# Counting products inside the next chunk's projections, first iterates of a Newton inversion taken in turn with evictions, and three half-precision copies moved from GpSimd to ScalarE

## The chip, the core and the metric

The kernel runs on one core of a Trainium2 chip. The metric is the device time of one execution in microseconds (us), as the median of three runs. A core has five engines that work from queues of their own and meet only at semaphores: TensorE (PE; its weight loads are PEld), VectorE (DVE), ScalarE (ACT), GpSimd (POOL) and SyncE (SP), which here only issues transfers.

## What is computed

A block of two parts on x of 4 batches x 2048 tokens x 256 features, after a layer norm. One part is a recurrence over tokens, with u the normalised key:

```
Q, K, V = xn @ Wq.T + bq, xn @ Wk.T + bk, xn @ Wv.T + bv      # H = 128
def step((A, M), (q, k, v)):                                  # A starts as I, M as 0
    u = k / (norm(k) + eps);  Au = A @ u;  denom = 1 + u . Au
    A = A - outer(Au, Au) / denom
    M = M + outer(v, (k . q) * Au / denom)
    o = M @ q
attn = O @ Wo.T + bo
```

The other part is a mixture of 8 experts: a softmax gate, the two best experts of each token, their outputs `xn @ We[e].T + be[e]` weighed by the two renormalised gates. The result is x + attn + experts.

## The kernel before

**Chunks.** The tokens are cut into K = 16 chunks of 128 per batch, for B = 4 batches at once. A before a chunk is the inverse of I plus the sum of u u^T over all earlier tokens; this *prefix* matrix is kept for each chunk in `GR[:, grp(k), 0:P]`, with u^T beside it in `GR[..., P:2P]`.

**Stage 1, projections (8 to about 159 us).** A loop over g = 0 to 17, written for each engine by hand. For chunk g TensorE transposes x of chunk g+1 (`x_transpose`), multiplies chunk g by the weights of q, k, v and the gate in four tiles t = 0 to 3 (`project_qkv`, into the two banks `qb` in turn), transposes u and q of chunk g-1 (`uq_transpose`) and adds its gram product to `psS` (`gram`). VectorE evicts the tiles (`keep_qkv(g, t)`), makes u (`pad_norms`, `make_u`) and takes the layer norm's statistics of chunk g+4 (`stats`). ScalarE normalises, takes the squares for the norms (`norms`), and keeps the transposes (`keep_uq`) and the prefix (`keep_prefix`, semaphore `prefix_kept`). x is loaded into a ring of three times four chunks.

**Choosing experts.** After each four chunks (a quarter q) VectorE ranks the gate's logits: `choose_first`, `choose_other` and `weights` in chunks 4, 8 and 12. A counting product, `count(q)` on TensorE (17 short matmuls into `psC`), gives each token its row in its expert's list; `places(q)` on VectorE turns it into addresses in chunks 5, 9 and 13. GpSimd scatters the tokens' rows by them (`send`, an indirect DMA of L744): 32 for each quarter, two quarters in stage 1 and two in stage 2. `rows_out[k]` counts the scatters that have landed; the ring's slots are loaded anew only after that (chunks 12 to 15 take the slots of 0 to 3), and the statistics of chunks 14 and 15 both wait for the load of the last.

**Stage 2, inversions (about 159 to 376 us).** NS = 8 slots s, each with a bank of PSUM, invert two prefixes in turn (n = 0: chunk s+1, n = 1: chunk s+8; slot 7 has chunks 0 and 15), then blocks of 64 (n = HALVES), by Newton iterations. One iteration is a product `T` (the matrix by the iterate `Xr`), its eviction to `Vr` by VectorE (L1389), a product `X` (L1711), and its eviction to `Xr` by ScalarE. The first products are in float16: `Sr` is the matrix cast to it (`stage_high`, L753) and `Sl` the rest (`stage_low`, L765), both on GpSimd for n = 0; for n = 1 ScalarE casts `Sr`. The first iterate (`first_x`, L1370 on VectorE) is a scaled identity minus the scaled matrix. After the iterations come `AU` (the inverse by u), `G` and `TR`, each with an eviction by ScalarE. The order of all this is a list `turns`, which a small planner (`turns_of`) computes from estimated costs; each engine walks through it in order, and `product_at`, `dve_at`, `act_at`, `pool_at` say for each step at which count of a semaphore (`product`, `by_dve`, `by_act`, `by_pool`) it is done. GpSimd walks through it too, with its scatters between, at the end clears `Sr` of each slot (L831), so that ScalarE can pack blocks of 64 into it (`pack_blocks`), and packs the float32 blocks itself.

**Stage 3 (376 us to the end)** loads the gathered rows, multiplies them by the experts' weights, factors the blocks and sums up.

The lines that set the seam between the first two stages are on GpSimd

```
pool.wait_ge(prefix_kept, K - 1)
for s in range(NS - 1):
    stage_high(s, 0)
...
for s in range(NS - 1):
    stage_low(s, 0)
```

and on VectorE

```
dve.wait_ge(prefix_kept, K - 1)
for s in range(NS - 1):
    first_x(s, 0)
```

Of the kernel before, what the change touches and what calls it, by code (L numbers as in the profile page):

```python
# [10 lines left out]
ALU = mybir.AluOpType  # L11
# [86 lines left out]
def build(nc, x, wqkvg, bias_row, we, be_bo, wo, out):  # L98
# [96 lines left out]

    STARTS = [1.0 * s for s in range(NS - 1)] + [28.0]
# [12 lines left out]
    for s in range(NS):  # L209
        if s < NS - 1:  # L210
            dve_at.add((s, 0, "I", 0))
    for step in ("R", "L"):
        for s in range(NS - 1):
            pool_at.add((s, 0, step, 0))
    for step in ("R", "L"):
        pool_at.add((NS - 1, 1, step, 0))
    for i, (s, n, step, it) in enumerate(turns):
        nit, low = nit_of(s, n), low_of(s, n)
# [38 lines left out]
    with ExitStack() as ctx:  # L257
# [427 lines left out]
        def _(pool):  # L685
# [69 lines left out]
            def stage_low(s, n):  # L755
                if n == HALVES or n == 1 and s < NS - 1:
# [55 lines left out]
            for s in range(NS - 1):  # L812
                stage_high(s, 0)
# [117 lines left out]
        def _(act):  # L931
# [56 lines left out]
            for g in range(K + 2):  # L988
# [14 lines left out]
                if g >= QK and g % QK == 0 and g < K:  # L1003
                    second_weight(g // QK - 1)
            def pack_blocks(s, to):
# [140 lines left out]
        def _(dve):  # L1146
# [122 lines left out]

            dve.wait_ge(consts_ready, 5)  # L1270
# [7 lines left out]
            for g in range(K + 2):  # L1278
# [51 lines left out]
            for k in range(QK, 2 * QK):  # L1330
                dve.wait_ge(rows_out[k], SENT)
            dve.wait_ge(consts_ready, CONSTS1)


# [24 lines left out]
            def bc_b(a):  # L1359
                return a[:].unsqueeze(1).broadcast_to([P, B, P])  # L1360

            def first_x(s, n):
                if n == HALVES:
                    dve.wait_ge(by_act, act_at.at[s, n, "R", 0])
                    start, scales, whole, first = start64, scales64, Sr[s][:], firstI64
                else:
                    k = chunk_of(s, n)
                    c = grade_of(k)
                    (start, scales), whole, first = grades[c], GR[:, grp(k), 0:P], firstI[c]
                v.scalar_tensor_tensor(Xr[s][:], whole, -X16 * scales[0] * start * start, bc_b(first),  # L1370
                                       ALU.mult, ALU.add).then_inc(by_dve, 1)

            dve.wait_ge(prefix_kept, K - 1)
# [615 lines left out]
```

## Time and profile before

| | |
|---|---|
| median of 3 runs | 758.23 us (754.97 to 760.22) |
| the profiled execution | 758.45 us, span 756.7 us |
| mean granted clock of TensorE | 0.971 |
| busy share: TensorE, VectorE, ScalarE, GpSimd | 92%, 70%, 55%, 55% |
| stage 1, stage 2, stage 3 | to 159, to 376, to 757 us |

The profile is one execution, and its own time is 758.45 us; what lies around its span is 1.75 us. Busy shares are means over stages with different limits. A timeline row gives the start, the time from the first start to the last end of what is merged in it, the engine, the line, the operation with tiles, how many, and in brackets the idle time of the engine ahead of it and what ended it. "issue" stands for idle time in which the engine waited for nothing that the profile shows.

### The profile page before, as it was taken

Reading aid. Unit: us, or ns where it says so; the run is one execution under the profiler, and the core shown is the slowest. Engines: PE = TensorE matmul, PEld = TensorE weight load, DVE = VectorE, ACT = ScalarE, POOL = GpSimd, SP = SyncE. Lnnn points to the kernel's source line nnn. Section 1 sums busy time; section 2 is a strip of 40 time slices with the busy share of each in tenths; the row PEclk is TensorE's granted clock in tenths of the full one; section 3 lists DMA queues with packets and bytes.
Section 4 is the critical chain, followed back from the end, with each engine's and each line's share of the span. In section 5 each row is a group of like instructions: output and inputs, shape, how many; then the busy total and the mean of one; then the engine's idle time right before and its main releaser. Section 6 shows DMA issues by size and latency. Waiting matters only on the chain.

```text
span 756.7 us, 16486 instructions
## 1 busy us (share of the span) xinstructions
PE 698.7 (92%) x5389; PEld 602.0 (80%) x5389; DVE 532.8 (70%) x1214; ACT 414.3 (55%) x962; POOL 413.4 (55%) x445
## 2 busy tenths in 40 slices
PE   6898898968999998899999999999899979999995
PEld 3566666647998898889787878788787858999995
DVE  4788878689566846986749975045359963588786
ACT  4668776737748853985025555544235625454441
POOL 4003777758788788800037777730137777443442
PEclk9999999989999999999969999999999989999999
DMA  9502664402222271000047766750038876799997
GB/s 290 214 28 70 181 177 141 142 21 77 105 83 77 93 202 58 1 2 2 2 122 209 201 200 202 199 157 0 15 96 263 252 222 215 219 307 305 297 298 241
DMA packets 96894, 113.24 MB, mean 150 GB/s; under 512 B 8908, under 2 KB 87352, under 8 KB 96568
## 3 DMA queue, kind: packets, MB, share of 16 engines
q1 hardware_dynamic: 83000, 74.43, 34.2%
q0 software_dynamic: 13824, 37.91, 13.9%
q8 instruction: 40, 0.66, 0.4%
q14 instruction: 30, 0.25, 0.1%
HBM read 59.71 MB, written 52.59 MB: 148 GB/s over the span
## 4 chain that ended last, share of the span: by engine, by line
PE 55%; DVE 26%; POOL 8%; issue 5%; ACT 3%; DMA 2%; SPq 0%; DVEq 0%; POOLq 0%; ACTq 0%
PE qb L1600 8%; DVE work L1470 6%; DVE prod L1467 6%; PE pYb L1778 4%; POOL rows L744 4%; PE pU L1916 3%; PE pP L1907 3%; PE bank L1749 3%; PE bank L1703 3%; PE bank L1711 2%; POOL rows L794 2%; PE pOT L1815 2%; DVE Vr L1389 2%; PE pP L1871 2%; PE pOT L1816 2%
## 5 line engine op out<-in xcount | busy, mean ns | idle before, releaser
L885 POOL DMA_INDIRECT ys<-xs x144 | 150.8, 1047 | 73.4 <-ACT xs L933 42.0
L744 POOL DMA_INDIRECT rows<-ring,place x128 | 126.1, 985 | 43.7 <-issue 42.4
L1778 PE MATMUL pYb<-we_sb,xsT 128*128 x576 | 144.4, 392 | 1.4 <-ACT xsT L933 1.0
L1778 PEld LDWEIGHTS pYb<-we_sb,xsT 128*128 128x128 f32 x576 | 103.4, 195 | 21.4 <-issue 9.4
L933 ACT ACTIVATE xs<-pYb,xs 128x256 f32<-128x256 f32 x144 | 60.4, 471 | 76.7 <-PE pYb L1778 76.7
L1600 PE MATMUL qb<-wq,qx 128*128 128x392 f32 x256 | 91.6, 507 | 5.6 <-DVE qkv L1187 5.6
L1389 DVE SCALAR_TENSOR_TENSOR Vr<-bank,twoI 128x512 f16<-128x512 f32 x123 | 75.1, 681 | 12.5 <-PE bank L1698 12.5
L1600 PEld LDWEIGHTS qb<-wq,qx 128*128 128x128 f32 x256 | 48.1, 196 | 40.0 <-issue 8.9
L933 ACT ACTIVATE xsT<-pYb 128x512 f32<-128x512 f32 x72 | 42.9, 597 | 56.9 <-PE pYb L1766 56.9
L917 POOL TENSOR_TENSOR xin<-xin,yin 128x1024 f32<-128x1024 f32 x16 | 39.0, 2440 | 59.3 <-DMA yin<-ys 59.2
L933 ACT ACTIVATE Xr<-bank 128x512 f16<-128x512 f32 x100 | 56.2, 606 | 15.5 <-PE bank L1711 13.7
L1711 PE MATMUL bank<-Vr,Xr 128*128 128x128 f16 x492 | 51.1, 225 | 6.9 <-DVE Vr L1389 6.9
L1698 PE MATMUL bank<-Xr,Sr 128*128 128x128 f16 x492 | 51.3, 226 | 5.2 <-ACT Xr L933 1.8
L1187 DVE TENSOR_TENSOR qkv<-qb,bias_bc 128x392 f32<-128x392 f32 x64 | 35.8, 562 | 22.1 <-PE qb L1600 21.5
L1470 DVE SCALAR_TENSOR_TENSOR work<-prod,RD,work 128x992 f32<-128x992 f32 (+30 forms) x62 | 46.6, 752 | 2.2
L1766 PE MATMUL pYb<-ident,xs 128*128 128x128 f32 x288 | 45.1, 282 | 1.2 <-DMA xs<-rows 1.2
L1467 DVE TENSOR_TENSOR prod<-work 128x992 f32<-128x992 f32 (+30 forms) x62 | 43.2, 696 | 2.2
L1698 PEld LDWEIGHTS bank<-Xr,Sr 128*128 128x128 f16 x492 | 34.8, 101 | 11.9 <-ACT Xr L933 5.5
L1711 PEld LDWEIGHTS bank<-Vr,Xr 128*128 128x128 f16 x492 | 36.0, 101 | 9.9 <-DVE Vr L1389 7.4
L1766 PEld LDWEIGHTS pYb<-ident,xs 128*128 128x128 f32 x288 | 36.7, 146 | 7.8 <-DMA xs<-rows 1.6
L1505 DVE TENSOR_TENSOR LT<-GR,RDall 32x128 f32 (+1 forms) x32 | 9.1, 285 | 44.8 <-ACT GR L933 44.3
L962 ACT ACTIVATE ksq<-qkv 128x128 bf16<-128x128 f32 x64 | 19.7, 316 | 36.8 <-DVE qkv L1187 36.7
(242 smaller groups left out, 1629.8 us busy)
## 6 DMA issues: line engine op xcount, KB each, us to landing
xs<-rows SPq DMA_DIRECT2D x144, 129.0 KB, 2.6
yin<-ys SPq DMA_DIRECT2D x32, 512.0 KB, 6.4
ring<-in_x SPq DMA_DIRECT2D x16, 512.0 KB, 8.7
xin<-in_x SPq DMA_DIRECT2D x16, 512.0 KB, 5.5
out<-obuf SPq DMA_DIRECT2D x16, 512.0 KB, 3.8
v_dram<-qkv SPq DMA_DIRECT2D x16, 256.0 KB, 2.6
GR<-v_dram SPq DMA_DIRECT2D x16, 256.0 KB
ys<-xs POOLq DMA_INDIRECT x144, 3.3
```

The costliest lines, as they stand in the source:

```text
L744: gp.indirect_dma_start(rows[r], bass.IndirectOffsetOnAxis(ap=place[:, q, r, t:t + 1], axis=0), ring[q % 3][:, t, columns(r)], None).then_ ...
L885: gp.indirect_dma_start(ys[r], bass.IndirectOffsetOnAxis(ap=xs[slot][:, t, id_of(r)].bitcast(I32), axis=0), xs[slot][:, t, x_of(r)], None) ...
L917: gp.tensor_tensor(xin[par][:], xin[par][:], yin0[par][:], ALU.add).then_inc(in_summed, 1)
L933: return nc.scalar.activation(o, i, ACT.Copy, scale=scale)
L1389: ins = v.scalar_tensor_tensor(o, pA[s][:], -1.0 / X16 if it < low else -1.0, bc_b(twoI), ALU.mult, ALU.add)
L1467: st.done(v.tensor_tensor(prod[:, 0:r], work[:, c:c + 1, :].broadcast_to([P, r, BLK]), work[:, c + 1:BLK, c:c + 1].broadcast_to([P, r, BLK ...
L1470: st.done(v.scalar_tensor_tensor(work[:, c + 1:BLK], prod[:, 0:r], RD[:, c:c + 1], work[:, c + 1:BLK], ALU.mult, ALU.subtract, reverse1=True))
L1600: ins = mm(qb[t % 2][:, 0:NQ], qx[g % 2][:, t, c], wq[:, c], start=(c == 0), stop=(c == DC - 1))
L1698: ins = mm(pA[s][:, b], Sr[s][:, b], Xr[s][:, b], start=True, stop=not both)
L1711: ins = mm(pA[s][:, b], x[:, b], vn[:, b], start=True, stop=not both)
L1766: ins = tr(pXs[n % 2][:, t, c], xs[slot][:, t, at + c * P:at + (c + 1) * P], ident[:])
L1778: ins = mm(pYs[n % 2][:, t], xsT[n % 2][:, t, c], we_sb[:, c, bass.ds(at, D)], start=(c == 0), stop=(c == DC - 1))
```

## The change

1. `count(0)`, `count(1)` and `count(2)` move from the end of chunks 4, 8 and 12 to between tiles 1 and 2 of the projections of chunks 5, 9 and 13. On VectorE `places` moves behind the eviction of tile 2 there.
2. The first iterates of slots 0 and 1 are made in chunk 15 of stage 1, ahead of the evictions of tiles 2 and 3, that of slot 2 at the end of stage 1, those of slots 3 to 6 one by one between the first evictions of stage 2. VectorE's wait for the second quarter's scatters (`rows_out[4]` to `[7]`; `Xr` lies on the ring's memory) moves with the first of them into chunk 15. Each waits for its own prefix alone.
3. The casts `Sr` of slots 2, 4 and 6 for n = 0 go from GpSimd to ScalarE, after its stage 1.

```
-    for s in range(NS):
-        if s < NS - 1:
+    firsts_at = {}
+    for s in range(NS - 1):
+        if s < EARLY_FIRSTS:                                   # 3
             dve_at.add((s, 0, "I", 0))
-    for step in ("R", "L"):
-        for s in range(NS - 1):
-            pool_at.add((s, 0, step, 0))
+        else:
+            firsts_at.setdefault(max(turns.index((s - 2, 0, "T", 0)), 0), []).append(s)
+        (act_at if s in ACT_HIGHS else pool_at).add((s, 0, "R", 0))   # (2, 4, 6)
+    for s in range(NS - 1):
+        pool_at.add((s, 0, "L", 0))
...
             for s in range(NS - 1):
-                stage_high(s, 0)
+                if s not in ACT_HIGHS:
+                    stage_high(s, 0)
...
+            for i in range(2):
+                act.wait_ge(qb_full[i], 2 * K)
+            for s in ACT_HIGHS:
+                act.wait_ge(prefix_kept, chunk_of(s, 0))
+                copy(Sr[s][:], GR[:, grp(chunk_of(s, 0)), 0:P]).then_inc(by_act, 1)
...
                 if 1 <= g < K + 1:
                     make_u(g - 1)
+                if g == K:
+                    first_x(2, 0)
                 if q >= 0 and g % QK == 0 and g < K:
                     choose_first(q)
+                if g == K - 1:
+                    for k in range(QK, 2 * QK):
+                        dve.wait_ge(rows_out[k], SENT)
+                    dve.wait_ge(consts_ready, CONSTS1)
+                    first_x(0, 0)
+                if g < K:
+                    keep_qkv(g, 2)
                 if q >= 0 and g % QK == 1 and g < K:
                     places(q)
-                if g < K:
-                    keep_qkv(g, 2)
+                if g == K - 1:
+                    first_x(1, 0)
...
-            dve.wait_ge(prefix_kept, K - 1)
-            for s in range(NS - 1):
-                first_x(s, 0)
...
             for i, (s, n, step, it) in enumerate(turns):
...
+                for q in firsts_at.get(i, ()):
+                    first_x(q, 0)
...
-                    project_qkv(g)
+                    project_qkv(g, 0, 2)
+                    if g > QK and g % QK == 1:
+                        count(g // QK - 1)
+                    project_qkv(g, 2, B)
...
-                if g >= QK and g % QK == 0 and g < K:
-                    count(g // QK - 1)
```

TensorE, end of chunk 4 and chunk 5 (`psS` is the gram product, `psC` the count, `tx` the transposes of x, `qb` the projections, two matmuls to a tile). Before:

```order
L1618 MATMUL psS<-qkv 128x128 x4
L1625 MATMUL psC<-chosen,before_me 128x256
L1626 MATMUL psC<-taken,ones 128x256
L1628 MATMUL psC<-chosen,ones 128x2x120
...
L1628 MATMUL psC<-chosen,ones 128x2x8
L1591 MATMUL tx<-ident,ring 128x128 x8
L1600 MATMUL qb<-wq,qx 128x392 x8
```

After:

```order
L1641 MATMUL psS<-qkv 128x128 x4
L1614 MATMUL tx<-ident,ring 128x128 x8
L1623 MATMUL qb<-wq,qx 128x392 x4
L1648 MATMUL psC<-chosen,before_me 128x256
L1649 MATMUL psC<-taken,ones 128x256
L1651 MATMUL psC<-chosen,ones 128x2x120
...
L1651 MATMUL psC<-chosen,ones 128x2x8
L1623 MATMUL qb<-wq,qx 128x392 x4
```

The 17 products of the count now stand behind the transposes and two of the four tiles of the next chunk; the same holds in chunks 9 and 13.

VectorE, from u of chunk 14 through chunk 15 to the first evictions of stage 2 (`qkv1` is chunk 15, the number behind `Xr` and `Vr` is the slot). Before:

```order
L1207 TENSOR_TENSOR qkv0<-qkv0,rn 128x4x128
L1187 TENSOR_TENSOR qkv1<-qb0,bias_bc 128x392
L1187 TENSOR_TENSOR qkv1<-qb1,bias_bc 128x392
...
L1207 TENSOR_TENSOR qkv1<-qkv1,rn 128x4x128
L1370 SCALAR_TENSOR_TENSOR Xr0<-GR,firstI0 128x512
...
L1370 SCALAR_TENSOR_TENSOR Xr6<-GR,firstI2 128x512
L1389 SCALAR_TENSOR_TENSOR Vr0<-bank0,twoI 128x512
L1389 SCALAR_TENSOR_TENSOR Vr1<-bank1,twoI 128x512
L1389 SCALAR_TENSOR_TENSOR Vr2<-bank4,twoI 128x512
```

After:

```order
L1226 TENSOR_TENSOR qkv0<-qkv0,rn 128x4x128
L1301 SCALAR_TENSOR_TENSOR Xr0<-GR,firstI0 128x512
L1206 TENSOR_TENSOR qkv1<-qb0,bias_bc 128x392
L1301 SCALAR_TENSOR_TENSOR Xr1<-GR,firstI1 128x512
L1206 TENSOR_TENSOR qkv1<-qb1,bias_bc 128x392
...
L1226 TENSOR_TENSOR qkv1<-qkv1,rn 128x4x128
L1301 SCALAR_TENSOR_TENSOR Xr2<-GR,firstI1 128x512
L1412 SCALAR_TENSOR_TENSOR Vr0<-bank0,twoI 128x512
L1301 SCALAR_TENSOR_TENSOR Xr3<-GR,firstI1 128x512
L1412 SCALAR_TENSOR_TENSOR Vr1<-bank1,twoI 128x512
L1301 SCALAR_TENSOR_TENSOR Xr4<-GR,firstI1 128x512
L1412 SCALAR_TENSOR_TENSOR Vr2<-bank4,twoI 128x512
```

Two first iterates stand among the evictions of chunk 15, one at its end, and the eviction of slot 0's first product now has three ahead of it instead of seven, with only one of them at the seam.

GpSimd, from the second quarter's scatters to the third's. Before:

```order
L744 DMA rows<-ring,place 67584x258 x32
L753 CAST Sr<-GR 128x512 x7
L765 TENSOR_TENSOR Sl<-GR,Sr 128x512 x7
L731 COPY ring<-token 128x16x2
L734 COPY ring<-weight 128x16x2
L744 DMA rows<-ring,place 67584x258 x32
```

After:

```order
L755 DMA rows<-ring,place 67584x258 x32
L764 CAST Sr<-GR 128x512 x4
L776 TENSOR_TENSOR Sl<-GR,Sr 128x512 x7
L742 COPY ring<-token 128x16x2
L745 COPY ring<-weight 128x16x2
L755 DMA rows<-ring,place 67584x258 x32
```

Three of seven casts are gone. ScalarE, from its last two evictions of stage 1 on, before:

```order
L933 ACTIVATE GR<-tu1 128x2x128
L933 ACTIVATE QT<-tu1 128x256
L933 ACTIVATE Xr0<-bank0 128x512
L933 ACTIVATE Xr1<-bank1 128x512
L933 ACTIVATE Xr2<-bank4 128x512
L933 ACTIVATE Xr0<-bank0 128x512
```

After:

```order
L945 ACTIVATE GR<-tu1 128x2x128
L945 ACTIVATE QT<-tu1 128x256
L945 ACTIVATE Sr2<-GR 128x512
L945 ACTIVATE Sr4<-GR 128x512
L945 ACTIVATE Sr6<-GR 128x512
L945 ACTIVATE Xr0<-bank0 128x512
L945 ACTIVATE Xr1<-bank1 128x512
```

The three casts stand ahead of its first eviction of an iterate.

## Rows read from the trace of the kernel before

**Rows 1.** The page, part 4: the chain that ended last, by engine.

```profile
PE 55%; DVE 26%; POOL 8%; issue 5%; ACT 3%; DMA 2%; SPq 0%; DVEq 0%; POOLq 0%; ACTq 0%
```

**Rows 2.** Waits in 158 to 300 us: us in total, times, longest.

```profile
POOL rows L744 <- issue: 17.8, 61, 0.3
...
ACT Sr L933 <- POOL Sr L831: 7.0, 1, 7.0
```

**Rows 3.** The chain in order of time: start us, length us, piece.

```profile
107.65 2.55 DMA rows<-ring,place
...
233.89 0.98 POOL rows L744
...
295.45 0.53 POOL Sr L831
...
296.44 0.42 ACT Sr L933
```

**Rows 4.** Timeline of TensorE, chunks 4, 8, 12, first round, second G.

```profile
58.14 0.28 PE L1625 MATMUL psC<-chosen,before_me 128*128 128x256 bf16 x1 [2.42 <-DVE chosen L1243]
...
94.29 0.28 PE L1625 MATMUL psC<-chosen,before_me 128*128 128x256 bf16 x1 [2.42 <-DVE chosen L1243]
...
133.57 0.28 PE L1625 MATMUL psC<-chosen,before_me 128*128 128x256 bf16 x1 [1.01 <-DVE chosen L1243]
...
166.37 0.61 PE L1711 MATMUL bank<-Vr,Xr 128*128 128x128 f16 x4 [4.80 <-DVE Vr L1389]
...
297.53 0.39 PE L1725 MATMUL bank<-ident 128*128 128x512 f16 x1 [1.91 <-ACT Vn L933]
```

**Rows 5.** Timeline of GpSimd: start, length, instruction, [idle before, releaser].

```profile
67.16 1.20 POOL L744 DMA_INDIRECT rows<-ring,place  x1 [6.02 <-issue]
...
148.84 0.96 POOL L744 DMA_INDIRECT rows<-ring,place  x1 [0.30 <-issue]
158.96 7.22 POOL L753 CAST Sr<-GR 128x512 f16<-128x512 f32 x7 [9.17 <-ACT GR L933]
166.16 7.84 POOL L765 TENSOR_TENSOR Sl<-GR,Sr 128x512 f16<-128x512 f32 x7
...
214.93 0.62 POOL L753 CAST Sr<-GR 128x512 f16<-128x512 f32 x1
215.64 1.16 POOL L765 TENSOR_TENSOR Sl<-GR,Sr 128x512 f16<-128x512 f32 x1
```

**Rows 6.** Timeline of VectorE.

```profile
61.76 0.57 DVE L1187 TENSOR_TENSOR qkv<-qb,bias_bc 128x392 f32<-128x392 f32 x1 [0.93 <-PE qb L1600]
...
64.06 0.42 DVE L1257 TENSOR_TENSOR pos<-psC,region 128x256 f32<-128x256 f32 x1
...
66.03 0.18 DVE L1268 CAST place<-posf 128x32 int32<-128x32 f32 x1
...
99.55 0.57 DVE L1187 TENSOR_TENSOR qkv<-qb,bias_bc 128x392 f32<-128x392 f32 x1 [2.40 <-PE qb L1600]
...
115.01 0.75 DVE L1157 BATCH_NORM_STATS2 bnst<-ring 128x6 f32<-128x256 f32 x2 [3.32 <-DMA ring<-in_x]
...
155.99 0.57 DVE L1187 TENSOR_TENSOR qkv<-qb,bias_bc 128x392 f32<-128x392 f32 x1 [0.75 <-PE qb L1600]
...
158.94 6.78 DVE L1370 SCALAR_TENSOR_TENSOR Xr<-GR,firstI 128x512 f16<-128x512 f32 x7 [0.31 <-ACT GR L933]
...
216.85 4.91 DVE L1370 SCALAR_TENSOR_TENSOR Xr<-GR,firstI 128x512 f16<-128x512 f32 x8
```

**Rows 7.** Stretches: us from and to, busy time per engine, PEclk, DMA.

```profile
55.00:58.00 3.00, 0.72 (x7) 0.53 (x5) 2.90 (x11) 2.08 (x11) 0.00 (x0) 1.00 0.17 50
94.00:96.00 2.00, 1.71 (x18) 1.67 (x19) 1.89 (x15) 1.98 (x3) 1.61 (x2) 0.71 0.93 307
96.00:98.00 2.00, 2.00 (x11) 1.95 (x10) 1.01 (x7) 1.02 (x4) 1.48 (x2) 0.50 0.32 116
98.00:100.00 2.00, 2.00 (x7) 1.04 (x6) 0.45 (x1) 2.00 (x5) 1.40 (x2) 0.94 0.23 83
```

More of the change, by code:

```diff
@@ L194, in needs, with high_by_act @@
         return [slot_of[k] + ("TR", 0) for k in pair_of(s)]
+    EARLY_FIRSTS = 3
+    ACT_HIGHS = (2, 4, 6)
+    def high_by_act(s, n):
+        return n != first_of(s) or n == 0 and s in ACT_HIGHS
     STARTS = [1.0 * s for s in range(NS - 1)] + [28.0]
@@ L217, in build @@
     for i, (s, n, step, it) in enumerate(turns):
+        for q in firsts_at.get(i, ()):
+            dve_at.add((q, 0, "I", 0))
         nit, low = nit_of(s, n), low_of(s, n)
@@ L755, in stage_low @@
             def stage_low(s, n):
-                if n == HALVES or n == 1 and s < NS - 1:
+                if high_by_act(s, n):
                     pool.wait_ge(by_act, act_at.at[s, n, "R", 0])
@@ L1268, in places, with bc_b, first_x @@
                 v.tensor_copy(place[:, q], posf[:].rearrange("p (r n) -> p r n", r=RANKS)).then_inc(place_ready, 1)
+            def bc_b(a):
+                return a[:].unsqueeze(1).broadcast_to([P, B, P])
+            def first_x(s, n):
+                if n == HALVES:
+                    dve.wait_ge(by_act, act_at.at[s, n, "R", 0])
+                    start, scales, whole, first = start64, scales64, Sr[s][:], firstI64
+                else:
+                    k = chunk_of(s, n)
+                    c = grade_of(k)
+                    dve.wait_ge(prefix_kept, k)
+                    (start, scales), whole, first = grades[c], GR[:, grp(k), 0:P], firstI[c]
+                v.scalar_tensor_tensor(Xr[s][:], whole, -X16 * scales[0] * start * start, bc_b(first),
+                                       ALU.mult, ALU.add).then_inc(by_dve, 1)
             dve.wait_ge(consts_ready, 5)
@@ L1328, in totals @@
                 v.tensor_copy(tail_place[:], pos[:, 0:RANKS]).then_inc(tail_ready, 1)
-            for k in range(QK, 2 * QK):
-                dve.wait_ge(rows_out[k], SENT)
-            dve.wait_ge(consts_ready, CONSTS1)
             def make_table():
@@ L1357, in make_table @@
                                        ALU.mult, ALU.add).then_inc(table_ready, 1)
[L1359 to L1371, printed above, removed]
-            dve.wait_ge(prefix_kept, K - 1)
-            for s in range(NS - 1):
-                first_x(s, 0)
             dve.wait_ge(uq_full, 2 * K)
@@ L1383, in _ @@
                 last = step == "X" and it == nit - 1
+                for q in firsts_at.get(i, ()):
+                    first_x(q, 0)
                 if step in ("T", "V") or last or step == "AU" and n == 0:
@@ L1674, in wait_to_start @@
             def wait_to_start(s, n):
-                if n == first_of(s):
+                if high_by_act(s, n):
+                    pe.wait_ge(by_act, act_at.at[s, n, "R", 0])
+                else:
                     pe.wait_ge(by_pool, pool_at.at[s, n, "R", 0])
-                else:
-                    pe.wait_ge(by_act, act_at.at[s, n, "R", 0])
                 pe.wait_ge(by_dve, dve_at.at[s, n, "I", 0])
```

## The prediction

> **What bounds the kernel now.** I read the page first. TensorE is on the chain that ended last for 55% of the span, VectorE for 26%, GpSimd for only 8% [rows 1]. The share says little about this change, which touches the projections (8 to 159 us) and the first half of the inversions (159 to 296 us). So I read the chain in order of time there, then the timeline of each engine.
>
> From 174 to 296 us GpSimd never waits for another engine: the gaps before its scatters are 0.3 us each, never more [rows 2], and the chain runs along its scatters from 234 us on and leaves them only at 295.98 us, when the first clearing of `Sr` (L831) has ended and ScalarE packs into it [rows 3]. ScalarE stood idle for 7.0 us ahead of that packing [rows 2], and since its queue is in order, the evictions of `AU` behind it stood too: TensorE lost 1.91 us at the second `G` product [rows 4]. So the end of this stage is GpSimd's: 137 us of work that starts at 158.96 us, when the last prefix is kept, with seven casts (7.22 us) and seven subtractions (7.84 us) [rows 5]. Whatever shortens that queue or starts it earlier should move the end; what is saved elsewhere between 160 and 296 us should not, while GpSimd stays last.
>
> In the projections TensorE is the bound in a plain chunk. In the chunks that choose experts it stops ahead of the counting product: 2.42 us in chunk 4, 2.42 us in chunk 8, 1.01 us in chunk 12 [rows 4], because the product waits for `choose_other` at the end of VectorE's chunk. VectorE then waits in turn for the next projections, 0.93 us in chunk 5 and 2.40 us in chunk 9 [rows 6]. But in chunk 10 VectorE waits 3.32 us for the load of x into the ring [rows 6]. That load can go only when GpSimd has scattered the old rows of that ring slot, in a queue that began at 67.16 us [rows 5], once `places` of chunk 5 had ended (66.03 + 0.18 us) [rows 6].
>
> **The counting products (first part).** They keep their instructions; only the place changes. In chunk 5 TensorE now has its transposes and two projections done before it counts, so VectorE takes tile 0 as soon as it is free: 61.76 - 0.93 = 60.8 us. It then does tile 0, the norms, tile 1 and u (about 2.0 us without the wait between), then tile 2 (0.5 us), and starts `places` near 63.4 us instead of 64.06 [rows 6]. `places` ends 0.7 us earlier, and so does everything in GpSimd's first two quarters. The chunk itself gains about 1.05 us, since VectorE is then full.
>
> In chunk 8 the gain would be 2.4 us, but it meets the load in chunk 10, which comes only 0.7 us earlier: the rest turns into a longer wait there (3.32 + 1.05 + 2.4 - 0.7 = about 6 us). **After chunk 10 stage 1 is ahead by 0.7 us, not by 3.5.** In chunk 12 VectorE waits for ScalarE's exponential anyway; TensorE takes tile 2 of chunk 13 as soon as tile 0 is kept, and no longer carries the count between the chunks: 0.8 of its wait of 1.01 us. Sum so far 1.5 us.
>
> **TensorE's clock in chunk 11.** TensorE will stand idle around the late load twice, an estimated 3.5 and 2.2 us (the 6 us above, less what it still has to do). What idle time can do: after the 2.42 us in chunk 8 the granted clock was at its lower level, 1.2 GHz, in 96 to 98 us (0.50), and partly in the stretches beside it (0.71, 0.94), while the same 2.42 us in chunk 4 left it at 1.00 (2.4 GHz) [rows 7]. The work missed is 2 x (0.29 + 0.50 + 0.06) = 1.7 us for one fall. Part would be hidden in the second idle stretch. I take 0.5 us, between 0 and 1.7.
> The Trainium skill (TensorE: Matmul & The Clock Gate, HAM oscillation) has the clock fall to half when TensorE pauses for a load again and again; by that rule the fall comes here for certain, the charge is the 1.7 us of the third rival, and not the half that I take. Rows 7 show it falling after one pause of 2.42 us and not after another.
>
> **First iterates within stage 1.** `first_x` of 0 and 1 stand between evictions of chunk 15. Each takes 0.61 us where GpSimd does no cast (eight in 4.91 us) [rows 6]. VectorE had 0.75 us idle ahead of tile 3 of chunk 15 [rows 6] and, as an estimate, 0.2 ahead of tile 2, so of the 1.2 us that two take some 0.2 is late; ScalarE's norms, its copies and the last prefix, which starts GpSimd, follow it: -0.2 us. The wait for the second quarter's scatters moves there too. Ahead of the change they end at 148.84 + 0.96 us [rows 5], and landing took 2.55 us in the one such row of the chain [rows 3], so 152.35 - 0.7 = 151.7 us after. Without the change VectorE would be there when u of chunk 14 is made, one eviction (0.57) and both gaps before tile 3: 155.99 - 0.75 - 0.57 - 0.2 = 154.5, and with it 154.5 - 1.5 = 153.0 us. I cost the wait at nothing: 1.3 us of cover (a fall of the clock only adds to it). Behind it stand the evictions of tiles 2 and 3 of chunk 15, and everything that follows.
>
> **GpSimd's queue at the seam.** Three of the seven casts go to ScalarE. They cost 7.22/7 = 1.03 us each while VectorE made first iterates, and 0.72 us with none beside it (from 214.93 to 215.64, the start of the next instruction) [rows 5]. VectorE's first iterates slowed too: 6.78/7 = 0.97 us against 0.61 [rows 6]. So the overlap costs GpSimd 0.3 us for each first iterate. After the change four casts and seven subtractions remain, 4 x 0.72 + 7 x 1.12 = 10.7 us, and five first iterates (2 to 6) fall on them: 5 x 0.33 = 1.65. That is 12.4 instead of 15.06: **2.7 us saved**. Bounds: with no collision 4.3; with each iterate blocking GpSimd for its whole 0.61 us, 1.3.
> The Trainium skill (SBUF — State Buffer, Who interferes with whom) says that a VectorE instruction with two SBUF inputs and a GpSimd instruction that reads SBUF block each other for the whole instruction. By it the saving would be the 1.3 us of the lower bound. The rows agree that they collide, but at 0.3 us an instruction, not 0.6.
>
> **First iterates in turn and casts on ScalarE.** ScalarE's three casts, 0.6 us each, come before its first eviction, at about 162.2 us; today it is some 4.8 us later, as TensorE waits that long for VectorE [rows 4], which works through the seven iterates first [rows 6]. That moves the ramp of the TensorE, VectorE and ScalarE side by some 3.5 to 4.8 us on top of stage 1. It is not added: at 296 us these engines wait for GpSimd. TensorE had lost 1.91 us there, ScalarE 7.0, so their side stays ahead and **the ramp is hidden**. If GpSimd's gain were the larger of the two, the ramp would cover it.
>
> **The sum.** 0.7 (placing of quarter 0) + 0.8 (chunk 13) - 0.5 (clock) - 0.2 (iterates in chunk 15) + 2.7 (GpSimd) = 3.5 us. After 296 us the order is unchanged and the rest shifts as a whole. The profiled execution took 758.45 us (span 756.7), 0.2 above the median of 758.23, so both give 755.0 us.
>
> **Rivals.** *Clean seam:* neither collision nor clock: 0.7 + 0.8 - 0.2 + 4.3 = 5.6, so 752.8. For it: VectorE's iterates are now spread, one between two evictions. Against: five still stand beside GpSimd's reads.
> *Both collide:* clock 1.7 and blocking in full: 0.7 + 0.8 - 1.7 - 0.2 + 1.3 = 0.9, so 757.5. For it: the idle time in chunks 10 and 11 grows.
> *The ramp decides:* if ScalarE's idle time at 296 us is not GpSimd's doing alone, the change gives the ramp's 4.8 us, the 1.3 us of stage 1, the 1.9 us of TensorE's wait and, as an estimate, 1.5 more of ScalarE's backlog of 7.0: 9.5, so 748.9. Against it: GpSimd's gaps never exceed 0.3 us, so nothing but its own queue could have let it end earlier.
> *Slower: the placing of the first quarter comes late.* The count now stands behind two projections, and `places` behind a third. If these wait for VectorE, `places` of chunk 5 ends later than today's 66.2 us, and every us of it starts GpSimd's 64 scatters later, and with them the load in chunk 10 and the wait for the second quarter in chunk 15. The other terms give 0.8 - 0.5 - 0.2 + 2.7 = 2.8 us, so it decides from 69.0 us on; an end at 71.2 gives 758.45 + 5 - 2.8 = 760.7 us, and each us by which the second quarter's landing outruns the 1.3 us of cover comes on top, with two evictions, ScalarE's prefix and GpSimd behind it. Against it: tiles 0 and 1 of chunk 5 need only evictions that VectorE has done before it ends `choose_other`, at which the count starts today (58.14 us [rows 4]).
> That the change does not do what it says is ruled out by the order of the instructions, which shows each of the moves.
>
> **How the numbers follow.** Forecast 755.0: 0.46. Clean seam: 0.22. Both collide: 0.16. Ramp: 0.10. Slower: 0.06. The 2 in 10 left out are nearly all of the ramp's case and of the slower one, so the range is 749.5 to 760; it includes the bounds of the two costs (752.8 and 757.5) and about 2 us on each side, as the runs before lie between 754.97 and 760.22. One per cent, 7.6 us, is about what a measurement can tell from no change. Faster by more: the ramp's case and a little of the clean seam, 0.13. Slower by more (over 765.8) needs the last case at its worst or something I did not see: 0.04. Within: 0.83.
>
> **What would show it.** Right: TensorE's gaps ahead of `psC` gone; `places` of chunk 5 near 65.5 us; VectorE's wait for the ring in chunk 10 near 6 us; GpSimd's casts starting near 158 us, its subtractions ending near 170.5 instead of 174.0, and ScalarE released by `Sr` L831's clearing 3 to 4 us earlier, with an idle time longer than 7.0 us ahead of it. Wrong: a wait for `rows` ahead of the first iterate in chunk 15; ScalarE's packing not waiting for GpSimd; GpSimd with gaps over 0.3 us between its scatters; or a difference that arises after 300 us, where I expect none.

## The result and the profile after

The changed kernel takes 755.38 us in the median of 20 runs (751.22 to 759.23), beside 757.93 us for the kernel before in 20 runs of the same chip. The ratio of the runs is 0.9955, with a 95% interval of 0.994 to 0.9969: faster by 0.45%, which is less than the one per cent that I had called "no change". The forecast was 755.0 us. The median agrees, but the terms do not: one cost came out more than 2 us too small, and a gain of 1.4 us was not in the sum at all.

The profiled execution of the changed kernel took 759.23 us, the longest of its 20. So the whole cannot be read from it; its stretches can. I go through them in order of time. The start of an execution shifts all marks: one and the same instruction in chunk 4 (the second `chosen` of VectorE) starts at 57.79 us in the profile before, at 57.75 us here, and between 56.41 and 58.02 us in the experiments. So where two profiles are compared closely, it is by the time from one mark to another within each.

**The counting products.** The timeline of TensorE; a tile of projections is four records of `qb`.

```profile
59.02 0.27 PE L1648 MATMUL psC<-chosen,before_me 128*128 128x256 bf16 x1
...
61.51 2.87 PE L1623 MATMUL qb<-wq,qx 128*128 128x392 f32 x8 [1.26 <-DVE qkv L1206]
...
97.00 2.87 PE L1623 MATMUL qb<-wq,qx 128*128 128x392 f32 x8 [1.41 <-DVE qkv L1206]
...
111.41 1.48 PE L1623 MATMUL qb<-wq,qx 128*128 128x392 f32 x4
115.95 2.95 PE L1623 MATMUL qb<-wq,qx 128*128 128x392 f32 x4 [3.06 <-DVE qkv L1206]
119.48 5.57 PE L1623 MATMUL qb<-wq,qx 128*128 128x392 f32 x8 [0.58 <-DVE qkv L1206]
...
138.46 0.27 PE L1648 MATMUL psC<-chosen,before_me 128*128 128x256 bf16 x1
...
164.95 0.40 PE L1735 MATMUL bank<-Vr,Xr 128*128 128x128 f16 x4 [0.91 <-DVE Vr L1412]
```

The counts no longer wait: their idle times of 2.42, 2.42 and 1.01 us [rows 4] are gone. Instead TensorE waits 1.26 and 1.41 us behind them, for the eviction of tile 0. And in chunk 11 it waits 3.06 us between tile 0 and tile 1, because VectorE, late from its wait in chunk 10, has not yet evicted the last tile of that chunk. (The last row belongs to the seam: ahead of the first of these products TensorE had waited 4.80 us [rows 4]; the longest wait ahead of any of them is 0.91 us now.) After that wait the same eight records that took 2.87 us at 97 us take 5.57. That is the clock:

```profile
114.00:116.00 2.00, 0.05 (x1) 0.08 (x1) 1.42 (x4) 0.16 (x1) 1.70 (x2) 0.81 0.64 235
116.00:118.00 2.00, 2.00 (x3) 1.09 (x4) 1.90 (x16) 1.97 (x9) 1.39 (x3) 0.50 0.65 196
...
122.00:124.00 2.00, 2.00 (x4) 1.01 (x3) 1.23 (x3) 0.40 (x2) 1.70 (x2) 0.50 0.37 132
124.00:126.00 2.00, 2.00 (x10) 1.39 (x9) 0.91 (x3) 0.31 (x2) 1.39 (x3) 0.63 0.27 97
```

These are stretches of 2 us; the third number from the end is the granted clock. It is 0.50 (1.2 GHz) from 116 to 124 us and partly in the stretches beside it, 10.2 us in all. The fall of rows 7 lasted 3.4 us. That one, in chunk 8, is gone in the changed kernel: its clock is 1.00 from 90 to 104 us.

**VectorE.** Its timeline:

```profile
65.56 0.18 DVE L1287 CAST place<-posf 128x32 int32<-128x32 f32 x1
...
114.58 0.75 DVE L1176 BATCH_NORM_STATS2 bnst<-ring 128x6 f32<-128x256 f32 x2 [6.37 <-DMA ring<-in_x]
...
156.70 0.68 DVE L1301 SCALAR_TENSOR_TENSOR Xr<-GR,firstI 128x512 f16<-128x512 f32 x1
...
163.28 1.01 DVE L1301 SCALAR_TENSOR_TENSOR Xr<-GR,firstI 128x512 f16<-128x512 f32 x1
...
166.98 1.55 DVE L1301 SCALAR_TENSOR_TENSOR Xr<-GR,firstI 128x512 f16<-128x512 f32 x1
...
217.69 5.06 DVE L1301 SCALAR_TENSOR_TENSOR Xr<-GR,firstI 128x512 f16<-128x512 f32 x8
```

`places` of chunk 5 ends 0.47 us earlier (66.03 in [rows 6]). Counted from the second `chosen` of chunk 4, it starts after 8.24 us in each of the three kernels with the old order and after 7.80 to 7.82 us in each of the eleven with the new one: 0.43 us gained. The wait for the ring in chunk 10 grew from 3.32 to 6.37 us and ends 0.43 us earlier, at 114.58 us: what was gained in chunks 5 and 8 beyond that became this wait. The first iterate in chunk 15 (156.70 us) has no wait for the scatters. A first iterate takes 0.68 us in stage 1 and 1.01 to 1.55 us where GpSimd's subtractions run beside it.

**GpSimd**, and below it ScalarE's packing that it releases:

```profile
66.68 1.20 POOL L755 DMA_INDIRECT rows<-ring,place  x1 [5.58 <-issue]
...
161.34 2.41 POOL L764 CAST Sr<-GR 128x512 f16<-128x512 f32 x4 [11.93 <-ACT GR L945]
163.72 9.62 POOL L776 TENSOR_TENSOR Sl<-GR,Sr 128x512 f16<-128x512 f32 x7
...
214.87 1.16 POOL L776 TENSOR_TENSOR Sl<-GR,Sr 128x512 f16<-128x512 f32 x1
...
226.78 1.18 POOL L776 TENSOR_TENSOR Sl<-GR,Sr 128x512 f16<-128x512 f32 x1
```

```profile
293.86 0.84 ACT L945 ACTIVATE Sr<-GR 64x256 f16<-64x256 f32 x2 [4.05 <-POOL Sr L843]
```

Placed beside the kernel before ([rows 5]; 228.95 and 296.01 us are the same instructions there), the stretches from mark to mark add up to the whole:

| stretch | before | after | difference |
|---|---|---|---|
| up to the end of the wait for the ring | 115.01 | 114.58 | -0.43 |
| from there to GpSimd's first cast | 43.95 | 46.76 | +2.81 |
| casts and subtractions (first start to last end) | 15.04 | 12.00 | -3.04 |
| to the subtraction of the second turn | 41.64 | 41.53 | -0.11 |
| two copies and eight scatters, to the next subtraction | 13.31 | 11.91 | -1.40 |
| from there to ScalarE's packing | 67.06 | 67.08 | +0.02 |
| packing starts at | 296.01 | 293.86 | -2.15 |

The gain of 1.40 us in the second turn is 0.51 us in the second copy (0.75 and 0.24 us) and 0.85 us in the scatters behind it. It is not firmly the change's: experiment 5, with the same instructions there, took 12.99 us for this stretch and not 11.91.

Behind the packing the order of instructions is the same. There this one execution loses its lead again, in the last stage. TensorE is busy for 28.14 us of the 30 us from 650 us on, where it was busy for 30.00 before, and VectorE stops for loads:

```profile
646.10 1.23 DVE L1572 TENSOR_TENSOR obuf<-pOut,yin 128x1024 f32<-128x1024 f32 x1 [1.76 <-DMA yin<-ys]
...
658.54 1.23 DVE L1572 TENSOR_TENSOR obuf<-pOut,yin 128x1024 f32<-128x1024 f32 x1 [1.37 <-DMA yin<-ys]
```

The other executions of the same kernel have spans down to 749.5 us. And from the packing to the end, where all fourteen kernels have the same order of instructions, the profiles take between 459.0 and 464.1 us, in no order of what was changed (460.7 before, 463.6 here). So I put this down to the one execution and not to the change; no experiment isolates it. This spread of 5 us behind the seam also blurs the medians of 6 or 12 runs below.

### The profile page after: what moved, and what is told of

Read it like the earlier page. It is cut to its first block and busy times, and to the rows that moved or that the text cites. A ratio compares the mean times of both kernels' runs of the same rounds, so it can differ in the third digit from the quotient of the medians.

```text
span 757.5 us, 16495 instructions
## 1 busy us (share of the span) xinstructions
PE 702.4 (93%) x5389; PEld 601.7 (79%) x5389; DVE 530.4 (70%) x1214; ACT 416.6 (55%) x965; POOL 407.6 (54%) x442
## 5 line engine op out<-in xcount | busy, mean ns | idle before, releaser
L1802 PE MATMUL pYb<-we_sb,xsT 128*128 x576 | 146.0, 395 | 2.0 <-ACT xsT L945 1.0
L1623 PE MATMUL qb<-wq,qx 128*128 128x392 f32 x256 | 96.0, 524 | 11.0 <-DVE qkv L1206 11.0
L1735 PEld LDWEIGHTS bank<-Vr,Xr 128*128 128x128 f16 x492 | 34.4, 99 | 10.7 <-DVE Vr L1412 7.0
```

The lines of the kernel that those rows point to most:

```text
L1623: ins = mm(qb[t % 2][:, 0:NQ], qx[g % 2][:, t, c], wq[:, c], start=(c == 0), stop=(c == DC - 1))
L1735: ins = mm(pA[s][:, b], x[:, b], vn[:, b], start=True, stop=not both)
L1802: ins = mm(pYs[n % 2][:, t], xsT[n % 2][:, t, c], we_sb[:, c, bass.ds(at, D)], start=(c == 0), stop=(c == DC - 1))
```

## The experiments

Twelve kernels. Each ratio is to the kernel before, in runs of the same batch (its median there: 758.1 for the first four, 758.35 for the next four, 759.1 for the last four). Theory A says: casts and clock decide. GpSimd's work at the seam brings the gain, and the longer wait in chunk 10 lets TensorE's clock fall and gives part of it back.

**1. All counts and placings back** where they were; iterates and casts stay changed.

```
-    project_qkv(g, 0, 2)
-    if g > QK and g % QK == 1:
-        count(g // QK - 1)
-    project_qkv(g, 2, B)
+    project_qkv(g)
...
+    if g >= QK and g % QK == 0 and g < K:
+        count(g // QK - 1)
```

> The changed kernel with the three counting products and places back at their old places; first iterates and casts stay as changed. Theory A (a longer wait for the load in chunk 10 lets TensorE's clock fall for some 10 us, and the moved counts cost more than they give): VectorE's wait in chunk 10 is 3.3 us again, the clock stays at 1.00 from 112 to 130 us, GpSimd's casts start near 159 us instead of 161.3, and the time is 753 to 755 us, 0.4 to 2.4 below the changed kernel's 755.4. Rival B (the prediction's sum: the moved counts give 0.8 to 1.3 us): 756.2 to 756.7.

754.13 us (12 runs), 0.9954 (0.9927 to 0.998). Moving the three counts is worth nothing net: without it the kernel is as fast. From the end of the wait for the ring to the casts ("ring to casts" from here on) it takes 44.11 us, not 46.76, and the packing starts at 292.10 us, earlier than with the change (293.86).

**2. All first iterates back** behind stage 1, ahead of the evictions.

```
-EARLY_FIRSTS = 3
+EARLY_FIRSTS = NS
...
+    dve.wait_ge(prefix_kept, K - 1)
+    for s in range(NS - 1):
+        first_x(s, 0)
```

> The changed kernel with all seven first iterates back in one block after stage 1; counts and casts stay as changed. Theory A (GpSimd ends last at the clearing of Sr, but only by about 1 us, since stage 1 ends 2.4 us late): the ramp of TensorE's side is 3.5 us later, of which some 1.5 to 2.5 show: 757 to 758 us, and ScalarE's idle time ahead of its packing goes to about 1 us. Rival B (GpSimd is last with room to spare, the ramp is hidden): 755.4 to 756.1. Rival C (GpSimd is not the bound at all): 759 to 760.

755.95 us (12 runs), 0.9976 (0.9956 to 0.9997). This seemed to fit the expectation that the iterates are worth little. But the half clock lasted only 3.4 us in this profile, and 10.2 us in that of the changed kernel; experiment 8 repeats the question without a fall.

**3. All casts back** on GpSimd.

```
-ACT_HIGHS = (2, 4, 6)
+ACT_HIGHS = ()
```

> The changed kernel with all seven casts Sr on GpSimd again; counts and iterates stay as changed. Theory A (GpSimd ends last at 294 us): its queue is 2.0 to 3.0 us longer and all of it shows, 757.4 to 758.4 us. Rival C (TensorE's side is the bound and GpSimd follows it): 755.4 within 0.5.

757.25 us (12 runs), 0.9992 (0.9968 to 1.0016). Most of the gain is gone. Seven casts take 5.00 us and the subtractions 8.75, 13.7 us together, and the packing starts at 295.71 us.

**4. Only the middle count back**, to the end of chunk 8.

```
-    if g > QK and g % QK == 1:
+    if g in (QK + 1, 3 * QK + 1):
         count(g // QK - 1)
...
+    if g == 2 * QK:
+        count(1)
```

> The changed kernel with only the middle counting product and its places back at the end of chunk 8 and in chunk 9; the other two stay moved. Theory A: the idle time is split between chunk 8 and chunk 10 as before, VectorE's wait in chunk 10 is 3.5 to 4 us instead of 6.4, the clock does not fall for 10 us in chunk 11, GpSimd's casts start near 158 us, and the time is 752 to 753.5 us. Rival D (the clock falls by the phase of the run, not by the length of this wait): the fall stays and the time is 755.4 within 0.7.

752.0 us (6 runs), 0.9933 (0.9906 to 0.9959): 3.4 us under the changed kernel by medians, as the theory expected, but only 1.7 by the two ratios, whose intervals overlap. The runs alone do not prove the gain; the profile and experiment 9 carry it. Chunks 10 and 11, VectorE's wait, TensorE's pauses and two stretches with the clock:

```profile
114.45 0.76 DVE L1176 BATCH_NORM_STATS2 bnst<-ring 128x6 f32<-128x256 f32 x2 [3.52 <-DMA ring<-in_x]
```

```profile
115.81 1.55 PE L1625 MATMUL qb<-wq,qx 128*128 128x392 f32 x4 [0.21 <-DVE qkv L1206]
119.33 2.87 PE L1625 MATMUL qb<-wq,qx 128*128 128x392 f32 x8 [1.97 <-DVE qkv L1206]
```

```profile
116.00:118.00 2.00, 1.36 (x4) 0.46 (x3) 1.89 (x15) 1.97 (x10) 1.51 (x2) 1.00 0.69 208
118.00:120.00 2.00, 0.67 (x2) 0.49 (x3) 1.86 (x8) 2.00 (x6) 1.39 (x3) 1.00 0.34 122
```

The load lands at the same time (114.45 and 114.58 us). TensorE, later by the pause and the count in chunk 8, still has work while VectorE waits, is idle for 0.21 and 1.97 us, and its clock stays at 1.00 in chunk 11. It falls in chunk 8 instead, for 3.4 us, as in the kernel before (0.74, 0.50 and 0.90 in the three stretches of 94 to 100 us), where VectorE's wait for the ring is still to come and hides it: ring to casts takes 43.60 us. A reader who sees only the wait of 2.42 us ahead of a count would not guess that it kept the clock up three chunks later.

**5. Extra products, put in the wrong place.** 34 products that nobody reads, behind tile 1 of chunk 11: the 17 of one count, twice (the expectation calls them 18 and 36; the profile has 34). They are put in brackets here for short.

```
                     if g > QK and g % QK == 1:
                         count(g // QK - 1)
+                    if g == 11:
+                        for twice in range(2):
+                            (the 17 products of count(1))
                     project_qkv(g, 2, B)
```

> The changed kernel, with 36 extra products of TensorE (the 18 counting products of quarter 1 made twice more, into the same bank, read by nobody; about 2.4 us by the rows of one count) put into the pause of 3.06 us between tiles 1 and 2 of chunk 11. The output is unchanged. Nothing else waits for them, so they can only fill the pause and cost a few tenths. Theory A (the pause, not the amount of work, made the clock fall, and the half clock is the 3.3 to 3.8 us that chunk 11 lost): the granted clock stays 1.00 from 114 to 126 us, GpSimd's casts begin 3 us earlier (near 158 us instead of 161.3), and the time is 751.5 to 753 us. Rival B (the fall comes from what ran before the pause, or the loss of chunk 11 is the late load alone): the clock falls as before or the casts begin no earlier than 160.5 us, and the time is 755 to 756.5 us.

754.22 us (12 runs), 0.9946 (0.9925 to 0.9967). Neither expectation holds in full (the clock falls, as B says, but the time is below its range), and the reason is mine: the pause lies ahead of tile 1, not behind it. Here too it is 3.02 us long, the clock falls at its end, for 6.8 us, and the products come after that. Ring to casts is 46.80 us, as with the change, though the half clock was shorter; here the 34 products, many of them at half clock, stand behind it and take their own time.

**6. The load of chunk 15 on a semaphore of its own.** In both kernels the loads of chunks 14 and 15 raise one semaphore, so that the statistics of chunk 14, which VectorE makes in chunk 10, are released only by both.

```
-x_loaded = [sem(f"x_loaded{i}") for i in range(5)]
+x_loaded = [sem(f"x_loaded{i}") for i in range(6)]
...
-                    (0, 2), (1, 2), (2, 4), (2, 4))[k]
+                    (0, 2), (1, 2), (2, 3), (5, 1))[k]
```

> The changed kernel, with the load of chunk 15 counted on a semaphore of its own, so that VectorE's statistics in chunk 10 wait for the load of chunk 14 alone. Theory A (the shared semaphore makes the wait of 6.4 us, and with it TensorE's pause and the half clock): the wait for the ring at 114.6 us is gone or under 1 us, the clock stays at 1.00 from 114 to 126 us, and stage 1 ends 3.3 us earlier for the clock and up to 3 us more for the pause; from about 5 us on the scatters of chunk 7, which land at 151.7 us, hold up the first iterate in chunk 15, so the casts begin at 155.5 to 157.5 us and the time is 749.5 to 752 us. Rival B (something else late in chunk 10 takes the place of the load at once, the load of chunk 14 itself or the eviction): a wait of 3 us or more stays there, the clock falls as before, and the time is 754.5 to 756 us.

The wait at 114.58 us is not there any more; the clock is 1.00 from 112 to 126 us and TensorE busy in all of it. The casts start at 155.12 us, 6.2 us earlier; 1.1 us of that is the start of the execution, and counted from chunk 4 it is 5.1. 750.09 us (7 runs), 0.9912 (0.9877 to 0.9946). The cover that the forecast counted on in chunk 15 is now used up, as expected:

```profile
150.46 0.69 DVE L1301 SCALAR_TENSOR_TENSOR Xr<-GR,firstI 128x512 f16<-128x512 f32 x1 [3.46 <-DMA rows<-ring,place]
```

**7. Both: own semaphore and the middle count back.**

> The load of chunk 15 on a semaphore of its own, and the middle count and its placing as in the kernel before. Theory A (both edits cure one and the same thing): the time is that of the better of the two alone, 749.5 to 752.5 us, not the sum of their gains. Rival B (the two are independent, 3.4 us for the count and 3 to 5 us for the load): 747 to 749 us. If the time of the scatters decides (they land at 151.7 us), VectorE has a wait for the rows in chunk 15 in both kernels with the separate load.

749.84 us (6 runs), 0.99 (0.9864 to 0.9936). The two cure the same thing, their gains do not add. The wait for the scatters that the expectation named does not show in this profile; with the same first stage, experiment 11 has one of 2.02 us. It is, with experiments 6 and 11, the fastest version; these three cannot be told apart. It beats both kernels: the interval ends below that of the changed one (0.994 to 0.9969).

**8. The middle count and all first iterates back**: what the iterates' order is worth where the clock does not fall in chunk 11.

> The middle count as before, and all first iterates back behind stage 1; the three casts on ScalarE and the other two counts stay changed. The clock should not fall in chunk 11, so what the order of the first iterates is worth shows without it, against 752.0 us with them moved. Theory A (the casts carry the gain at the end of stage 1, the moved iterates about 0.5 us or less): 752 to 753.2 us, and the casts begin at 158 us in both. Rival B (the iterates in turn with the evictions are worth the 1.9 us of the wait of TensorE for the second product that went away): 753.6 to 755 us.

754.24 us (12 runs), 0.9952 (0.9925 to 0.9979), beside 752.0 for experiment 4: 2.2 us, though the intervals of the two ratios overlap. The marks in the two profiles agree with it. Experiment 4, then 8:

```profile
158.05 2.41 POOL L764 CAST Sr<-GR 128x512 f16<-128x512 f32 x4 [8.77 <-ACT GR L945]
160.43 9.61 POOL L776 TENSOR_TENSOR Sl<-GR,Sr 128x512 f16<-128x512 f32 x7
```

```profile
157.71 3.66 POOL L764 CAST Sr<-GR 128x512 f16<-128x512 f32 x4 [8.07 <-ACT GR L945]
161.34 9.59 POOL L776 TENSOR_TENSOR Sl<-GR,Sr 128x512 f16<-128x512 f32 x7
```

The moved iterates cost the start at most 0.17 us (ring to casts 43.60 and 43.43 us) and save the four casts 1.25 us, since hardly any is made beside them; the subtractions are equal. Another 1.1 us comes in the scatters of the second turn (11.90 and 12.99 us). That part is not shown to be theirs: experiment 5 has 12.99 us with the iterates moved, experiment 2 has 12.38 with them back.

**9. The extra products in the right place**, between tiles 0 and 1 of chunk 11.

```
+                        if g == 11 and t == 1:
+                            for twice in range(2):
+                                (the 17 products of count(1))
                         pe.wait_ge(qkv_ready, g * B + (t - 1))
```

> The changed kernel with the same 36 extra products as the fill before, which had been put behind tile 1 of chunk 11, where TensorE does not wait: now they stand between tile 0 and tile 1, in the pause of 3.06 us that ends at 115.95 us in the changed kernel. The output is unchanged. Theory A (the pause makes the clock fall, and the half clock in chunk 11 is what the chunk lost): the granted clock is 1.00 from 114 to 126 us, from the end of VectorE's wait for the ring to the first cast it takes 43.5 us instead of 46.8, and the time is 751.5 to 753 us. Rival B (idle time of other engines or the load itself lengthens chunk 11): 46 us or more between the two, and 754.5 to 756 us.

```profile
113.55 0.75 DVE L1176 BATCH_NORM_STATS2 bnst<-ring 128x6 f32<-128x256 f32 x2 [6.37 <-DMA ring<-in_x]
```

```profile
113.00 1.01 PE L1627 MATMUL psC<-chosen,ones 128*128 128x240 bf16 x15
114.83 1.58 PE L1631 MATMUL qb<-wq,qx 128*128 128x392 f32 x4 [0.82 <-DVE qkv L1206]
118.47 2.87 PE L1631 MATMUL qb<-wq,qx 128*128 128x392 f32 x8 [2.06 <-DVE qkv L1206]
```

```profile
116.00:118.00 2.00, 0.41 (x2) 0.00 (x0) 1.79 (x14) 2.00 (x7) 1.39 (x3) 1.00 0.65 196
```

```profile
157.19 2.41 POOL L764 CAST Sr<-GR 128x512 f16<-128x512 f32 x4 [8.77 <-ACT GR L945]
```

This is the cleanest of the twelve. VectorE waits 6.37 us as in the changed kernel, but TensorE's pause is filled down to 0.82 us and the granted clock is 1.00 from 112 to 126 us. Ring to casts is 43.64 us, not 46.76. 752.53 us (6 runs), 0.9908 (0.9885 to 0.993), an interval wholly below the changed kernel's (0.994 to 0.9969): 34 needless products make the kernel 2.9 us faster, by medians.

**10. The kernel before with the semaphore of its own**, nothing else.

> The kernel before, with only the load of chunk 15 on a semaphore of its own. Theory A (the wait for the ring binds stage 1 in both kernels, 3.3 us here, and GpSimd's start at the last prefix sets the end at 296 us): the wait of 3.32 us in chunk 10 is gone, the casts begin near 155.7 us instead of 158.96, and the time falls by 2.5 to 3.5 us, to 754.5 to 756 us. Rival B (the counting products' pauses are then the next bound, 2.4 us in chunks 8 and 1.0 in chunk 12, and take it back, or the half clock moves): less than 1.5 us, 756.5 to 758.5 us.

756.3 us (12 runs) beside 759.1, 0.9963 (0.9946 to 0.998), between the ranges of the two theories. The casts start at 156.58 us instead of 158.96, 0.9 later than theory A had them. So the shared semaphore cost the kernel before 2.4 us at the seam too. And on top of this repair the change without its middle count is worth 0.6% (0.9963 to 0.99 in experiment 7, 4.8 us), more than the 0.45% that the whole change has alone.

**11. Five casts on ScalarE** (slots 2 to 6), on top of experiment 7.

```
-ACT_HIGHS = (2, 4, 6)
+ACT_HIGHS = (2, 3, 4, 5, 6)
```

> The load of chunk 15 on its own semaphore, the middle count as before, and five of the seven casts on ScalarE (slots 2 to 6) instead of three. Theory A (GpSimd's queue alone sets the end of the first half; ScalarE has 3.6 us to spare at 296 us): each cast taken off is worth its 0.60 us, so the packing begins at 285.6 us instead of 286.8, and the time is 748.3 to 749.2 us. Rival B (ScalarE's first eviction, 1.1 us later behind five casts, moves the ramp and with it the places where the two sides meet): no gain or a loss, 749.8 to 751.5 us.

751.31 us (6 runs), 0.989 (0.9868 to 0.9912). The median speaks for the second theory, the ratio for no difference to experiment 7 (0.99); it is inconclusive to a microsecond. The profile says what limits it. GpSimd's two casts take 1.29 us, but from their start to the packing only 0.8 us are won (131.6 instead of 132.35). ScalarE now waits 1.01 us there instead of 3.57: with two more casts its own side is nearly as late as GpSimd's.

```profile
287.01 0.84 ACT L945 ACTIVATE Sr<-GR 64x256 f16<-64x256 f32 x2 [1.01 <-POOL Sr L843]
```

**12. The three iterates of stage 1 put behind it**, the other four in turn; on top of experiment 4.

> The changed kernel with the middle count as before, and the three first iterates that stood in stage 1 put behind it, ahead of the first eviction; the other four stay in turn with the evictions. It splits what moving the iterates is worth (752.0 us with all of it, 754.2 without). Theory A (the turn with the evictions carries it, by taking iterates away from beside the casts and by an earlier ramp): 752.0 to 752.8 us. Rival B (it is the three within stage 1, which no longer stand beside GpSimd's casts): 753.4 to 754.6 us, and the four casts take 3.3 us or more instead of 2.41.

```profile
156.07 3.33 POOL L764 CAST Sr<-GR 128x512 f16<-128x512 f32 x4 [8.00 <-ACT GR L945]
```

755.32 us (12 runs), 0.9961 (0.9937 to 0.9986). The casts take 3.33 us instead of 2.41, so it is the three iterates within stage 1 that keep VectorE away from them, as the second theory says. The time is even 0.7 us above its range, and 3.3 us above experiment 4 by medians. The profile explains 1.1 us of that: the packing starts 177.23 us after the wait for the ring, 1.1 us more than in experiment 4, and 0.9 of it is the casts. The rest may be noise, as the intervals of the two ratios overlap.

**Clock and length of the fall.** The profiles of the changed kernel and of experiments 2, 3, 5 and 9 hold the same work in chunk 11, but for the 34 products of the last two. What differs is how long the clock stayed at half:

| kernel | pause ahead of tile 1 | half clock in chunk 11 | ring to first cast |
|---|---|---|---|
| experiment 9 | 0.82 | none | 43.64 |
| experiment 2 (no iterates in stage 1) | 3.19 | 3.4 | 43.42 |
| experiment 3 | 3.82 | 6.8 | 44.48 |
| experiment 5 (34 products behind tile 1) | 3.02 | 6.8 | 46.80 |
| changed kernel | 3.06 | 10.2 | 46.76 |

3.4 us of half clock cost about nothing (experiment 8, without early iterates and without a fall, has 43.43 us), which fits the idle time that TensorE has behind them; 6.8 cost 0.8 us, 10.2 cost 3.1 us, with experiment 5 left out, as its products add to its stretch. The length of the pause does not order them. These are single executions. In chunk 11 the fall came in all four profiles with the pause of 3.0 to 3.8 us (the changed kernel, 2, 3, 5), and in none of the ten others.

## Why the prediction was right in its number, and where it was wrong

**Placing of quarter 0 (0.7 us).** Right in kind, a little too large: 0.43 us at `places`, counted from chunk 4, and 0.43 at the ring's wait. **Where the rest goes** was right: a longer wait in chunk 10, 6.37 us where I had said about 6.

**TensorE's clock in chunk 11 (0.5 us, bound 1.7): the step that failed.** It was mis-sized, and so was its upper bound. From the ring to the casts the changed kernel takes 2.8 us more than before and 3.1 us more than experiment 9. I had counted the work missed in one fall of 3.4 us, the one in rows 7. This fall lasted 10.2 us, and behind the first 3 us TensorE had no idle time left to hide it. The length of a fall is not a constant that one row can give.
The Trainium skill (TensorE: Matmul & The Clock Gate, HAM oscillation) describes a kernel whose clock falls at each of its waits for a load. With the pause of 3.0 to 3.8 us the traces agree with it, four profiles of four. The charge of 1.7 us that I had hung on it (that of the rival "both collide") was my own sum from rows 7, and is too small.

**Chunk 13 (0.8 us) and iterates in chunk 15 (-0.2).** Without the fall the stretch from the ring to the casts is 43.64 us (experiment 9) beside 43.95 before: 0.3 us in place of the 0.6 expected from the two terms. The iterates are near their 0.2: with them moved and the counts back it is 44.11 us (experiment 1), 0.16 more than before, and moving them back frees 0.17 us (experiment 8). So it is the gain of chunk 13 that was nearer 0.5 than 0.8. The cover held: no wait for the scatters with the change, and 3.46 us of it once stage 1 was faster by more than the cover (experiment 6).

**GpSimd at the seam (2.7 us).** Measured 3.04, between the bounds of 1.3 and 4.3. The parts were not those of the sum: the four casts overlap two iterates for only 0.3 and 0.5 us (0.60 us each, not 0.72), the seven subtractions are slowed instead (9.62 us, not 7.84), by four iterates and not five: 0.45 us for each iterate, where I had 0.33.
The Trainium skill (SBUF — State Buffer, Who interferes with whom) has such instructions of VectorE and GpSimd compete for shared ports under an exclusive lock. The trace agrees that both sides lose, but not that GpSimd stands still for whole instructions of VectorE: it loses 0.45 us for an iterate of 0.68, while an iterate grows to 1.55 us, 0.87 more, three quarters of a subtraction. The lock comes near for VectorE's side and not for GpSimd's, and GpSimd's was the one that counted.

**The second turn, not in the sum.** 1.40 us were gained between 215 and 229 us, where I expected nothing. Three of eight scatters beside VectorE's eight first iterates took 1.12, 1.45 and 1.50 us before; now two take 1.01 and 1.25, and the copy ahead of them is 0.51 us shorter. The two sides meet at another moment. As experiment 5 shows, the same kernel can also lose 1.1 us of this.

**The ramp (hidden).** Right that it is not on the path in full, wrong in what would show it: I expected ScalarE to be idle longer than the 7.0 us of rows 2 ahead of the packing, and it is 4.05. With stage 1 later by 2.4 us its own side came later too, while GpSimd's queue was shorter.

**The sum.** On record 0.7 + 0.8 - 0.5 - 0.2 + 2.7 = 3.5 us; from the profiled execution that gives 755.0 us, from the median of 758.23 it gives 754.7 and not 755.0. In the two profiles, up to the packing, it is 0.43 - 2.81 + 3.04 + 0.11 + 1.40 - 0.02 = 2.15 us; the medians give 2.6. That the forecast hit is luck: a cost of 2.8 us (I had a gain of 0.1 in this stretch) met a gain of 1.4 us that I had not seen, 0.3 more at the seam, and an uncertainty of the runs of the same size. The signs I had named show it too: the casts start at 161.3 us, not near 158, and the packing comes 2.15 us earlier, not 3 to 4. The rival that came nearest in its mechanism was "both collide". It charged the whole fall, and even so too little.

**What stays open:** why the half clock lasts 3.4 us in one execution and 10.2 in the next; what makes a scatter slow; and whether the median of experiment 12 is more than noise.

## What to carry to other kernels

Before a pause of TensorE is removed, look for the next wait that it will run into: if that one ends with a DMA, the gain only lengthens it, and a pause that was two short ones becomes a long one in which the clock can fall. One semaphore for two loads makes the first reader wait for the second load; here its split was worth 0.4% in either kernel (0.9963, and 0.9955 to 0.9912, where the intervals still touch), as much as the whole change. Work taken off the engine that is last is worth its full time only until the next engine is as late, which here, by the profile of experiment 11, took two more casts.

## What the runs showed of the hardware

- Filling a pause of TensorE of 3.06 us with 34 products whose result is not used kept the granted clock at 1.00, and made the kernel 2.9 us faster (experiment 9).
- The half clock after like pauses in the same place lasted 3.4, 6.8 and 10.2 us in different executions.
- VectorE's first iterates (two operands from SBUF) took 0.68 us alone, 1.01 to 1.55 us beside GpSimd's subtractions; its evictions `Vr` among them, with one input in PSUM, stayed at 0.61 to 0.69 us each. GpSimd's casts took 0.60 us with hardly an iterate beside them and 0.92 beside iterates made back to back (experiment 8).
- A scatter took 0.96 us in most places and up to 1.50 beside eight first iterates (the kernel before, experiment 5). In experiment 7 the same eight ran beside scatters of 0.96 us, from 211.08 us on. Overlap alone doesn't decide it.
